# Row maxima of the second key group's first half moved into the first layer, with banks shared by two spans

**Trace summary.** How to read it: one execution, slowest core, us unless ns; L and a number is a source line. 1 busy time by engine, 2 the same in 40 slices (tenths; PEclk the granted TensorE clock), 3 DMA queues, 4 the chain that set the end, 5 groups by cost and what they waited for, 6 DMA issues and landing times.

```text
span 1379.1 us, 19574 instructions
## 1 busy us (share of the span) xinstructions
PE 1340.5 (97%) x7017; PEld 871.5 (63%) x7017; DVE 754.0 (55%) x1954; ACT 522.6 (38%) x992; POOL 287.4 (21%) x315
## 2 busy tenths in 40 slices
PE   4999999999999999999999999999999999999999
PEld 3788888888887643333333333334688888888887
DVE  5443534435355679888899999994532222222212
ACT  3322212112112125677777777776311211111111
POOL 1111143124124120333322112211112111111111
PEclk9999999999999989999999999999999999999999
DMA  6212104154013410443233542446570020200100
GB/s 179 92 38 72 61 12 130 65 213 141 1 49 96 84 38 1 70 71 63 52 54 55 96 123 42 67 114 183 176 282 0 4 89 1 91 2 0 61 1 30
DMA packets 95648, 103.28 MB, mean 75 GB/s; under 512 B 50640, under 2 KB 58832, under 8 KB 94784
## 3 DMA queue, kind: packets, MB, share of 16 engines
q1 hardware_dynamic: 92112, 101.68, 27.3%
q10 hardware_dynamic: 3440, 0.36, 0.2%
HBM read 67.08 MB, written 34.41 MB: 74 GB/s over the span
## 4 chain that ended last, share of the span: by engine, by line
PE 91%; DVE 4%; issue 2%; ACT 1%; ACTq 1%; SPq 1%; DMA 0%; POOLq 0%; POOL 0%; DVEq 0%
PE psum L1833 17%; PE psum L1180 17%; PE psum L1717 10%; PE psum L809 9%; PE psum L1156 9%; PE psum L1696 9%; PE psum L1807 9%; PE psum L463 4%; PE psum L1431 3%; PE psum L340 2%; DVE masked_scores L830 1%; PE psum L475 1%; PE psum L254 1%; DVE rowmax L824 1%; PE psum L244 1%
## 5 line engine op out<-in xcount | busy, mean ns | idle before, releaser
L1866 ACT ACTIVATE probs<-psum 128x512 f32<-128x512 f32 (+1 forms) x608 | 311.5, 581 | 128.6 <-PE psum L1696 126.3
L830 DVE CUSTOM_DVE_ANT_0 masked_scores<-psum,mask 128x128 bf16<-128x128 f32 (+3 forms) x512 | 233.1, 484 | 35.8 <-PE psum L809 32.8
L809 PE MATMUL psum<-k_stack,q_stack 96*128 96x512 bf16 (+3 forms) x768 | 233.9, 332 | 7.0 <-DVE rowmax L830 3.6
L1696 PE MATMUL psum<-q_stack,k_stack 98*128 98x512 bf16 (+1 forms) x608 | 220.4, 374 | 0.3 <-ACT probs L1866 0.3
L824 DVE TENSOR_REDUCE rowmax<-psum 128x1 f32<-128x512 f32 x256 | 175.9, 687 | 13.7 <-PE psum L809 10.4
L1717 PE MATMUL psum<-probs,v_ones 128*32 128x512 f32 (+3 forms) x1536 | 164.3, 500 | 0.4 <-POOL probs L1650 0.4
L809 PEld LDWEIGHTS psum<-k_stack,q_stack 96*128 96x128 bf16 x768 | 73.6, 98 | 128.5 <-DVE rowmax L830 36.7
L1650 POOL TENSOR_SCALAR_AFFINE_SELECT probs<-probs 128x512 f32<-128x512 f32 x128 | 82.4, 644 | 329.1 <-ACT probs L1866 305.2
L2037 DVE SCALAR_TENSOR_TENSOR ffn_hid<-ffn_hid,psum 128x512 f32<-128x512 f32 (+1 forms) x44 | 30.2, 686 | 187.5 <-ACT ffn_hid L1900 187.5
L1656 POOL TENSOR_TENSOR ffn_hidL<-ffn_hid,ffn_hidH 128x512 fp32r<-128x512 f32 (+1 forms) x44 | 56.8, 1292 | 337.5 <-ACT ffn_hidH L1906 337.5
L1696 PEld LDWEIGHTS psum<-q_stack,k_stack 98*128 98x128 bf16 x608 | 57.6, 98 | 98.7 <-ACT probs L1866 67.1
(11 more groups left out here) (157 smaller groups left out, 2572.6 us busy)
## 6 DMA issues: line engine op xcount, KB each, us to landing
q_stack<-q_parts SPq DMA_DIRECT2D x90, 128.0 KB, 4.3
q_parts<-parts SPq DMA_DIRECT2D x48, 128.0 KB, 1.8
ffn_x<-L_attn_x SPq DMA_DIRECT2D x4, 1024.0 KB, 6.0
ffn_res<-L_attn_x SPq DMA_DIRECT2D x4, 1024.0 KB, 7.4
x<-ffn_res SPq DMA_DIRECT2D x16, 256.0 KB, 2.1
context<-ctx_out SPq DMA_DIRECT2D x64, 64.0 KB, 2.4
o_res<-x SPq DMA_DIRECT2D x4, 1024.0 KB, 5.7
ctx_sb<-context SPq DMA_DIRECT2D x16, 256.0 KB, 6.5
```

Of the source, the lines that this page charges most:

```text
L809: self.nc.tensor.matmul(self.psum[:, bank, self.columns(g, n)], self.q[g % SLOTS][0:SROWS, hh, P * qt:P * qt + P], self.k[g % SLOTS][0:SRO ...
L830: self.nc.vector.tensor_tensor_reduce(out=self.unused[:, n % plan.SRING, 0:keys], in0=scores, in1=self.mask[:, BANK - keys:BANK], scale=1. ...
L1696: nc.tensor.matmul(st_tile(g, n), k[slot][0:MROWS, P * kt:P * kt + P], q[slot][0:MROWS, hh:hh + together, q0:q0 + w], start=True, stop=Tru ...
L1866: nc.scalar.activation(probs_tile(g, u)[:, hh:hh + together, 0:units[u][2]], st_tile(g, a), ACT.Exp, scale=DH ** -0.5).then_inc(st_free, 1)
```

**Old kernel.**

| what | value |
|---|---|
| time, median of three | 1380.61 us |
| profiled execution: time, span | 1381.12 us, 1379.1 us |
| TensorE busy, of the span | 1340.5 us, 97% |
| VectorE busy | 754.0 us, 55% |
| ScalarE busy | 522.6 us, 38% |
| chain that ended last | TensorE 91%, VectorE 4%, issue 2% |
| 434 to 500 us, last chunks of the first layer: busy from 440 to 460 us | TensorE 18.98 us, VectorE 13.73 us |
| head of attention: busy from 520 to 530 us | TensorE 9.11 us, VectorE 9.56 us |

**Task.**

```python
x = x + 0.5 * ffn(layernorm(x), gate_w, up_w, down_w, gate_a, ..., down_b)
x = x + attention(layernorm(x), Wq, Wk, Wv, Wo)
x = x + 0.5 * ffn(layernorm(x), gate_w, up_w, down_w, gate_a, ..., down_b)
...
scores = jnp.einsum('bhgtd,bhkd->bhgtk', qg, k) / math.sqrt(DH)
scores = jnp.where(causal, scores, finfo.min)
attn = softmax(scores); ctx = jnp.einsum('bhgtk,bhkd->bhgtd', attn, v)
```

**Patch.** The first layer's last token group makes 72 row maxima in place of 48: all of group 0 and the first half of group 1. They take 54 banks in place of 48, in 18 places in place of 16, as two spans that fit side by side share a bank there too; a place that needs a bank back waits until the last span in it is reduced. The transposition of group 0's maxima stands two places earlier. In attention, group 0 does 48 spans. The statistics of the last tokens, which stood ahead of all of it on VectorE, are put between the first scores, and the steps that follow them some fills later. Two steps of the rotary parts stand behind the maxima of their place. At the end of attention the residuals of the second token group are added in pairs, each ahead of the next two low parts, and the reciprocal comes behind the first pair.

```diff
--- before.py
+++ after.py
@@ -602,6 +602,9 @@
                     offset += self.spans[-1][4]
         self.NS = len(self.spans)
         self.HALF = self.NS // 2
+        self.AHEAD = self.NS + self.HALF
+        banks = [(n, next(m for m in range(n, self.NS) if self.last_of[m])) for n in range(self.NS) if self.first_of[n]]
+        self.ahead_in = [(0, n, m) for n, m in banks] + [(1, n, m) for n, m in banks if m < self.HALF]
         units = [(kt, P * kt, BANK - P * kt) for kt in range(BANK // P)]
         units += [(kt, max(BANK, P * kt), T - max(BANK, P * kt)) for kt in range(QT)]
         heads_of = {BANK: 1, 3 * P: 1, 2 * P: 2, P: HPG}
@@ -616,8 +619,7 @@
     def order(self, g):
 
         first, second = range(self.HALF), range(self.HALF, self.NS)
-        rows = [(1, n) for n in first] if g == 0 else []
-        rows += [(1, n) for n in second]
+        rows = [(1, n) for n in second]
         before = len(rows)
         rows += [(2, n) for n in first]
         exps = [self.units[u][2] * heads + 60 for u, _, heads in self.fills]
@@ -654,9 +656,10 @@
 
         QC = self.QC
         if g == 0:
-            return [(at, ("scale", j, 0)) for j, at in enumerate((7, 8, 9, 10))] + \
-                   [(at, ("x1", j, 0)) for j, at in enumerate((11, 13, 15, 17))] + \
-                   [(at, ("product", QC + 1, k)) for k, at in enumerate((22, 25, 28, 31))]
+            return [(at, ("stats", j, 0)) for j, at in enumerate((1, 2, 3, 4))] + \
+                   [(at, ("scale", j, 0)) for j, at in enumerate((10, 11, 12, 13))] + \
+                   [(at, ("x1", j, 0)) for j, at in enumerate((14, 16, 18, 20))] + \
+                   [(at, ("product", QC + 1, k)) for k, at in enumerate((24, 27, 30, 33))]
         if g > QC + 1:
             return []
         c, shift = g - 1, 4 if g == 1 else 0
@@ -667,8 +670,8 @@
     def place_maxima(self):
 
         free = [(-self.SRING + n, self.SM + n) for n in range(self.SRING)]
-        released = self.NS
-        self.number = {(0, n): n for n in range(self.NS)}
+        released = self.AHEAD
+        self.number = {divmod(n, self.NS): n for n in range(self.AHEAD)}
         self.sm, self.after, held = {}, {}, {}
 
         def take(use):
@@ -797,28 +800,27 @@
     def key_rows(self, dve, slot):
         self.nc.vector.memset(self.k[slot][SROWS:P, :], -1.0).then_inc(self.key_rows_ready, 1)
 
-    def columns(self, g, n):
-
-        first, keys = self.plan.offset[n] if g else 0, self.plan.spans[n][4]
-        return slice(first, first + keys)
+    def columns(self, n):
+
+        return slice(self.plan.offset[n], self.plan.offset[n] + self.plan.spans[n][4])
 
     def row_max(self, pe, g, n, bank):
 
         _, hh, qt, k0, keys = self.plan.spans[n]
         self.wait_loaded(pe, g, n)
-        self.nc.tensor.matmul(self.psum[:, bank, self.columns(g, n)], self.q[g % SLOTS][0:SROWS, hh, P * qt:P * qt + P],
+        self.nc.tensor.matmul(self.psum[:, bank, self.columns(n)], self.q[g % SLOTS][0:SROWS, hh, P * qt:P * qt + P],
                               self.k[g % SLOTS][0:SROWS, k0:k0 + keys], start=True, stop=True).then_inc(self.sm_ps, 1)
 
     def reduce(self, dve, g, n, bank):
 
         plan = self.plan
         column, _, _, k0, keys = plan.spans[n]
-        scores, to = self.psum[:, bank, self.columns(g, n)], self.rowmax[:, column:column + 1]
+        scores, to = self.psum[:, bank, self.columns(n)], self.rowmax[:, column:column + 1]
         if n == 0 and g:
             dve.wait_ge(self.m_parts, g)
         if (g, n) == (0, 0):
             dve.wait_ge(self.const_ready, 4)
-        scored = plan.NS * g + n + (1 if plan.last_of[n] or not g else 2)
+        scored = plan.NS * g + n + (1 if plan.last_of[n] else 2)
         if column >= plan.RMAX:
             dve.wait_ge(self.sm_ps, scored)
             self.nc.vector.tensor_reduce(to, scores, mybir.AxisListType.X, ALU.max).then_inc(self.sm_free, 1)
@@ -949,17 +951,16 @@
             return (*merge.slots[2], *merge.slots[3])
         return merge.slots.get(at, ())
 
-    MAXIMA_FROM, MAXIMA_T_AT = 15, 32
+    MAXIMA_FROM, MAXIMA_T_AT = 15, 30
 
     def uses_at(t, at):
 
-        if t == NGROUP - 1 and MAXIMA_FROM <= at < MAXIMA_FROM + plan.NS / STEP:
+        if t == NGROUP - 1 and MAXIMA_FROM <= at < MAXIMA_FROM + len(plan.ahead_in) / STEP:
             n = STEP * int(at - MAXIMA_FROM)
-            return [("row_max", n + 2, 0)] if at % 1 else [("row_max", n, 0), ("row_max", n + 1, 0)]
+            turned = [("maxima_T", 0, 0)] if at == MAXIMA_T_AT else []
+            return [("row_max", n + 2, 0)] if at % 1 else turned + [("row_max", n, 0), ("row_max", n + 1, 0)]
         if at % 1:
             return []
-        if (t, at) == (NGROUP - 1, MAXIMA_T_AT):
-            return [("maxima_T", 0, 0)]
         here = [("merge", n, 0) for n in jobs(t, at)]
         if t == 1 and at in (0, 1, 2):
             here += [("weights", 2 * at, 0), ("weights", 2 * at + 1, 0)]
@@ -980,12 +981,17 @@
             first_use[t, at] = len(uses)
             uses += [use for use in uses_at(t, at) if use[0] != "merge" or use[1] >= WeightMerge.EARLY]
 
+    def released_spans(n):
+
+        g, _, last = plan.ahead_in[n]
+        return plan.number[g, last] + 1
+
     def released(use):
 
         kind, a, b = use
         return {"merge": (merge.job_low, a + 1), "weights": (heads.w_low, a + 1),
                 "x": (norm.low_done, TILES * a + b + 1), "x1": (norm1.low_done, TILES * a + b + 1),
-                "v": (heads.v_done, a + 1), "row_max": (maxima.sm_free, a + 1),
+                "v": (heads.v_done, a + 1), "row_max": (maxima.sm_free, released_spans(a)),
                 "maxima_T": (maxima.st_free, 1),
                 "product": (heads.vT_done, a + 1) if b == QC + 1 else (heads.cos_done, (QC + 1) * a + b + 1)}[kind]
 
@@ -1126,7 +1132,9 @@
             elif kind == "product":
                 heads.product(pe, a, b, bank)
             elif kind == "row_max":
-                maxima.row_max(pe, 0, a, bank)
+                g, first, last = plan.ahead_in[a]
+                for span in range(first, last + 1):
+                    maxima.row_max(pe, g, span, bank)
             elif kind == "maxima_T":
                 maxima.transpose(pe, 0, bank)
             else:
@@ -1268,9 +1276,15 @@
                 elif kind == "product" and b <= QC:
                     heads.rotate(dve, a, b, bank)
                 elif kind == "row_max":
-                    maxima.reduce(dve, 0, a, bank)
-                    if a == plan.NS - 1:
+                    g, first, last = plan.ahead_in[a]
+                    for span in range(first, last + 1):
+                        maxima.reduce(dve, g, span, bank)
+                    if (g, last) == (0, plan.NS - 1):
                         maxima.cut(dve, 0, plan.NS)
+            if t and at in (15.5, 16.5):
+                n = (QC + 1) * (t - 1) + QC + 1 - Heads.LAG + int(at) - 15
+                heads.rest_of(dve, n)
+                heads.last_part(dve, n)
             if at % 1:
                 return
             if t == NGROUP - 1 and at in (9, 18, 21):
@@ -1301,10 +1315,6 @@
                 dve.wait_ge(stored, 16 * TILES * t)
                 for j in range(TILES):
                     norm1.scale(dve, t - 1, j)
-            if t and at in (15, 16):
-                n = (QC + 1) * (t - 1) + QC + 1 - Heads.LAG + at - 15
-                heads.rest_of(dve, n)
-                heads.last_part(dve, n)
 
         for n, (t, c) in enumerate(chunks):
             turn(t, STEP * c)
@@ -1630,7 +1640,7 @@
 
             def beside(g, u):
 
-                if (g, u) == (0, 0):
+                if (g, u) == (0, 1):
                     norm1.reciprocal_deviation(pool, PROJECTED)
                 if 0 < g <= QC + 1 and u == QT:
                     heads.add_sine(pool, PROJECTED, g - 1)
@@ -1682,7 +1692,7 @@
                 elif n == 2:
                     pe.wait_ge(first.hid_done, NGROUP * FC)
                 else:
-                    pe.wait_ge(sm_free, NS)
+                    pe.wait_ge(sm_free, plan.AHEAD)
                     pe.wait_ge(st_free, 1)
 
             def scores(g, n):
@@ -1948,9 +1958,6 @@
 
             for j in range(TILES):
                 first.residual(dve, PROJECTED, j)
-            for j in range(TILES):
-                norm1.bn_stats(dve, PROJECTED, j, (first.y_done, TILES * PROJECTED + j + 1))
-            norm1.aggregate(dve, PROJECTED)
             for g in range(NKV - 1):
                 for what, a, b in plan.orders[g]:
                     if what == "row_max" and g + a < NKV:
@@ -1959,6 +1966,10 @@
                         maxima.reduce(dve, g + a, b, plan.sm["span", g + a, b][0])
                         if b == NS - 1:
                             maxima.cut(dve, g + a, plan.after["span", g + a, b])
+                    elif what == "stats":
+                        norm1.bn_stats(dve, PROJECTED, a, (first.y_done, TILES * PROJECTED + a + 1))
```

(13 more changed lines are left out.)

**Forecast.** The prediction took VectorE to bind the head of attention, TensorE the first layer's last token group, and a TensorE wait to cost time at attention's end. Terms -10.5 + 4.6 + 0.6 - 1.4 = -6.7 us gave 1373.9 us, range 1370.5 to 1378.0.

**Outcome.** Change in run time: -0.49%.

The changed kernel takes 1374.01 us, the median of five runs (1373.51 to 1374.70), against 1380.61 us: a ratio of 0.9951, with a 95% interval of 0.9937 to 0.9966. That is 6.6 us less; 1373.9 us was forecast, in a range of 1370.5 to 1378.0.

What follows compares the result with a forecast made beforehand.

Steps and rivals of the forecast that it cites:

- VectorE binds the head of attention, and taking 24 reductions out brings 10.5 us: Head of attention: first group of scores, 45.7 us, nearly all VectorE work; 24 of its 72 row maxima leave, gaining 10.5 us.
- The price of one reduction: Head of attention: mean VectorE time per row maximum, (233.1 + 175.9) / 768 = 0.53 us, so 24 free 12.8 us.
- Below some 33 us TensorE ... becomes the limit: Head of attention: TensorE was to set the length once the stretch fell below some 33 us, leaving 10.5 us of gain.
- The discount from 12.8 to 10.5: Head of attention: 12.8 us freed on VectorE, counted as only 10.5 us of gain because TensorE becomes the limit.
- lets TensorE start about 3 us sooner: Head of attention: statistics moved between the maxima remove no work, but TensorE starts about 3 us sooner and overlaps with them.
- Twenty-four more maxima cost 4.6 us: Last token group of the first layer, where TensorE binds: 0.19 us per maximum, 4.6 us for 24 more.
- Shared banks add 0.6 us of waits: First layer's last token group: pairs of maxima sharing a bank hold it longer, adding 0.6 us of waits.
- the feared stall: First layer: banks with two maxima released late stall TensorE at all 18 places, about 10 us with the multiplies' 4.6.
- That rival's sum: First layer loses about 10 us, head of attention returns only 9 or so: about 1384 us; slower by over 0.2%: 0.06.
- The wait of 1.42 us at the end of attention goes: End of attention: TensorE's wait for the residual sum behind a reciprocal and its transfer goes with residuals ahead, -1.4 us.
- The sum of -6.7 us: Whole kernel: -10.5 + 4.6 + 0.6 - 1.4 = -6.7 us, so 1373.9 us.

**Why the prediction came true, and which steps of it did not.**

The main cause: 24 row reductions left a stretch that VectorE binds for one that TensorE binds. With those 24 alone put back, the kernel took 1380.14 us in place of 1374.01, no faster than before (ratio 0.9998, 0.9989 to 1.0007); the head of attention took 47.92 us with them and 36.66 us without, and the first layer's last chunks 64.40 and 68.96 us. That is 11.3 us gained and 4.6 us paid.

**VectorE binds the head of attention, and taking 24 reductions out brings 10.5 us.** The mechanism held, and the stage got 10.07 us shorter than in the kernel before. TensorE's clock is no rival cause: two executions with the same program at that stage, at a granted clock of 0.95 and of 1.00, took 36.66 and 36.63 us there, and in the kernel before VectorE was idle for only 3.2 of the 47.0 us, which bounds what a faster TensorE could have brought. The price of one reduction was too high. The 0.53 us is taken from the busy times of the page's two groups of reductions, each for itself, but consecutive records of the two overlap, as VectorE's timeline of the changed kernel shows:

```profile
510.00 0.69 DVE L826 TENSOR_REDUCE rowmax<-psum 128x1 f32<-128x512 f32 x1
510.60 0.28 DVE L832 CUSTOM_DVE_ANT_0 masked_scores<-psum,mask 128x128 bf16<-128x128 f32 x1
```

The next instruction starts 0.60 us after one with a record of 0.69. VectorE's busy time fell by 43.84 - 32.43 = 11.4 us, 0.475 for each of the 24, and not by 12.8. Of these 11.4 the stage kept 10.0, as VectorE's idle time in it rose from 3.2 to 4.5 us.

**"Below some 33 us TensorE ... becomes the limit, so I count 10.5 us of gain."** This step failed. The stage ended at 36.66 us, so 33 us was never reached. With only 12 of the 24 moved the stage took 42.68 us (the kernel 1378.78): 5.2 us for the first dozen, 6.0 for the second, with no sign of another limit. The discount from 12.8 to 10.5 came out nearly right by luck, for other reasons: the overlapping records took 1.4 us off and the longer idle time another 1.4.

**Moving the statistics between the maxima "lets TensorE start about 3 us sooner and overlap with them".** TensorE did start sooner: its longest wait there fell from 2.86 to 0.7 us. But it was worth nothing. With the statistics put back ahead of the scores the kernel took 1373.96 us, and the stage 35.94 us in place of 36.66. TensorE's idle time there was not the bottleneck's.

**Twenty-four more maxima cost 4.6 us of TensorE in the first layer.** Confirmed: the last chunks take 68.96 us with 72 maxima and 64.40 us with 48, both with shared banks, a difference of 4.6 us.

**Shared banks add 0.6 us of waits.** The sign was wrong. With 48 maxima in shared banks the stage took 64.40 us, against 65.00 in the kernel before with a bank for each: 0.6 us less. Only 0.3 us of that are shorter waits (1.9 us in all, 2.2 before); what made the rest is not shown, as that run also keeps the moved rotary steps and the earlier transposition. With 72, TensorE waited 2.1 us for reductions in that stage. So the feared stall of half a microsecond and more at each of the 18 places, the way to 1384 us, didn't come about; VectorE had room, 51.1 us busy of 69.4. That rival's sum also reaches about 1384 us only if the multiplies' 4.6 us come on top of its 10 us; contained in them, as it says, they end at 1380 to 1382 us.

**The wait of 1.42 us at the end of attention goes.** It went, and with the old order of the residuals it was back at 1.43 us. But the kernel was only 1.0 us slower with it (1375.00 us), a difference whose intervals overlap. In the two traces some 0.45 us are given back ahead of the first down product of the second layer.

The sum of -6.7 us against -6.6 measured is thus in part luck, misses that cancel: the first layer cost 1.2 us less than forecast (3.96 for 5.2), while the reductions and the residuals brought somewhat less than forecast each (10.07 for 10.5, 1.0 for 1.4 by the times). The measured terms add up to -7.1 us, and the 0.5 us between that and the medians is not accounted for. The profiled executions differ by 7.6 us, more than the medians do; the profiled run of the changed kernel was the fastest of its five.

The section on the strategy of optimization in "Perfetto Trace Analysis" of the Trainium skill says that a kernel can have several regimes with different most-contended engines, and that interleaving them can help. This case's trace agrees: VectorE is busy for 93% of one stage and 62% of the one before it in the kernel before (43.84 of 47.00 us, 40.68 of 65.43), and work moved across the boundary gained 11.3 us for 4.6. The section on the most-contended engine of the same page warns that TensorE's busy share is no good measure of how close it is to its peak. The trace agrees here in so far as TensorE's record covers 41.41 of the 47.00 us at the head of attention, and yet that stage followed the number of VectorE's reductions.

**What to carry to other kernels.**

Where two neighbouring stages are bound by different engines, price a move by the two busy times of the moved work: what it frees on the engine that binds where it was, against what it costs on the engine that binds where it goes. Take the freed time from the distance between starts (0.60 us here for the reduction of 512 columns), not from the length of the records (0.69). Filling another engine's idle time at the start of a stage that it does not bind gained nothing here; check which engine's work sets the stage's length by moving half of it, and compare executions at different clocks where there are some.

**What the runs showed of the hardware.**

TensorE's clock fell to its lower level for some microseconds at the start of attention in the changed kernel, without a long wait. The windows view, first of the changed kernel and then of the run with the last tokens' statistics put back ahead of the scores:

```profile
500.00:510.00 10.00, 8.51 (x43) 4.15 (x41) 8.58 (x25) 4.36 (x9) 1.29 (x3) 0.95 0.49 126
510.00:520.00 10.00, 9.58 (x65) 3.45 (x61) 9.69 (x31) 6.52 (x12) 3.17 (x4) 0.88 0.00 1
```

```profile
500.00:510.00 10.00, 7.50 (x35) 3.55 (x38) 9.37 (x26) 4.31 (x9) 2.85 (x5) 0.89 0.51 127
510.00:520.00 10.00, 10.00 (x73) 4.00 (x76) 9.56 (x28) 7.34 (x15) 1.66 (x3) 0.94 0.00 0
```

The granted clock over the 20 us is 0.915 in both, a mix of 2.4 and 1.2 GHz (a score product of 512 columns lasts 0.38 us at the one level and 0.63 at the other). In the first, TensorE had three waits of 0.35, 0.72 and 0.42 us ahead of the fall; in the second it had one of 2.4 us. With the statistics interleaved and 72 reductions at the head the clock was 0.70 and 0.62 in these windows, without a wait of TensorE over 0.9 us there.

The same waits also came out the other way. With the residuals put back behind the reciprocal, a change that lies some 460 us later, TensorE had the same three waits at the start of attention, and the clock stayed at 1.00. So these waits do not decide alone whether it falls, and what decides is not shown. The fall cost nothing at this stage, 36.66 us with it and 36.63 without, since VectorE binds there.

"TensorE: Matmul & The Clock Gate" of the Trainium skill says in its section on what is happening that the throttled level is the default and that activity releases it. The rows agree only in part: the clock fell where TensorE's work came in short pieces between waits on VectorE, but in one of two executions with the same pieces and waits it did not fall.
